# An attention kernel's probability blocks, turned by VectorE in 32x32 squares that DMAs then put in place

## The chip, the cores and the metric

The kernel runs on one core of a Trainium2 chip. The metric is device time in microseconds (us), the median of several executions. A core has five engines that run their own instruction streams and meet at semaphores: TensorE (PE in the profile, with PEld for its weight loads), VectorE (DVE), ScalarE (ACT), GpSimd (POOL) and SyncE (SP), which here does nothing but issue DMAs. The DMAs themselves run on 16 DMA engines.

## The reference, cut to what matters

A layer norm, an attention layer and a residual, then a layer norm, a mixture-of-experts block and a residual. Four batches of 1,024 tokens with 128 features; 16 query heads of width 64 share 4 key/value heads; everything is float32.

```python
q = _apply_rope(q, cos, sin)
k = _apply_rope(k, cos, sin)
scores = jnp.einsum('bkgqd,bkpd->bkgqp', qg, k) * scale
...
scores = jnp.where(causal, scores, jnp.float32(-1e+30))
probs = jax.nn.softmax(scores, axis=-1)
out = jnp.einsum('bkgqp,bkpd->bkgqd', probs, v).reshape(b, H, s, D)
out = out.transpose(0, 2, 1, 3).reshape(b, s, H * D)
return out @ Wo
```

## The kernel before

Attention is cut into 128 steps: 4 batches (b) of 4 key/value heads (g) of 8 steps (s). A step handles two heads (h = 0, 1) and two tiles of 128 query rows, a "big" one that sees 5 to 8 key tiles and a "small" one that sees 4 to 1, so that each step has 18 blocks of 128x128 probabilities. I call the 8 steps of one g a group; a hardware loop runs the groups in the middle of a batch. All buffers and semaphores are laid out by hand: each engine's program is written out in order, and a wait_ge holds up everything behind it on that engine.

What a step does, for step s, in the order of PE's program (`step`, L545):

- `score_rows` (L473) makes the scores in the PSUM banks rows[0] and rows[1], the big tile first. Each score is three matmul passes (high and low parts of q and k), and one more with a triangle of -1e30 (L495).
- DVE takes the row maxima (L1160), ACT the exponentials with their sums (L783), into probs.
- `turn_probs` (L497) transposes the 18 probability blocks of the step before on PE, and two blocks with the inverse sums, four at a time into three PSUM banks in turn (MOVES = 5 groups of four). ACT copies two of the groups (L792), DVE three (L1174), to probsT.
- `outputs` (L520) multiplies the values with probsT of the step two before, and DVE scales the result by the inverse sums (L1188). POOL spreads these (L1006).
- The small tile's scores go to the same two banks as the big tile's, so they are made after the big exponentials and after the outputs of an older step.
- In 6 of 8 steps PE projects a part of q or k for later (L434 to L436). Its rotation goes over ACT (L762), a pair of DMAs from SP that swap even and odd partitions (L340), POOL (L1017, L997, L1022), ACT's high part (L771) and DVE's low part (L1152).

SP also copies keys to a second buffer (kk, kl), values and slabs of the weights, 18 DMAs in a group of 8 steps. At the edges of a batch the output projection, the value projection and layer norms are added. After step 127 comes the mixture of experts, which the change leaves alone but for one or two semaphore counts.

Of the kernel before, what the change touches and what calls it, by code (L numbers as in the profile page):

```python
# [34 lines left out]
MOVES = 5  # L35
BY_ACT, BY_DVE = (0, 4), (1, 2, 3)
# [32 lines left out]
def moves(n):  # L69

    mixed = (2 * (n + 1) + 3) // 4 * 4
    firsts = [*range(mixed, BLOCKS - 2, 4), *range(0, mixed, 4), BLOCKS - 2]
    assert len(firsts) == MOVES
    return [(q, min(q + 4, BLOCKS)) for q in firsts]


def groups_first(s, last):

    return 4 if s % STEPS_P == 0 else 2 if s == STEPS_G - 1 or s == 2 and not last else 3


def item_of(n, q):

    for item, (big, h) in enumerate(((1, 0), (1, 1), (0, 0), (0, 1))):
        if block_at(n, big, h) <= q < block_at(n, big, h) + widths(n)[big]:
            return item
# [38 lines left out]
def build(nc, io, out):  # L125
    with ExitStack() as ctx:
# [43 lines left out]
        probs = sb("probs", [128, 2, BLOCKS * 128])  # L170
        probsT = sb("probsT", [128, 2, (BLOCKS + 2) * 128])
# [8 lines left out]
        flat = probs[:, :, :].rearrange("p a t -> p (a t)")  # L180
        ninth = [flat[:, n * HALF:n * HALF + HALF] for n in range(9)]
# [20 lines left out]
        def w_pair(part, k):  # L202
# [15 lines left out]
        turn_bank = [bank(f"turn{i}") for i in range(2)]  # L218
        o_out, proj_bank = bank("o_out"), bank("proj_bank")
        ring = [*turn_bank, proj_bank]  # L220
# [20 lines left out]
        turn_full, kept_act, kept_dve, pv_done, o_kept = map(sem, (  # L241
            "turn_full", "kept_act", "kept_dve", "pv_done", "o_kept"))
# [31 lines left out]

        def turn_kept(eng, sigma, j):

            if j in BY_ACT:
                eng.wait_ge(kept_act, len(BY_ACT) * sigma + BY_ACT.index(j) + 1 + len(BY_ACT))
            else:
                eng.wait_ge(kept_dve, len(BY_DVE) * sigma + BY_DVE.index(j) + 1 + len(BY_DVE))  # L280
# [18 lines left out]
        def _(sp):  # L299
# [59 lines left out]
            def step(b, g, s, last):  # L359

                if s == 0:
                    copy_keys(b, g)
# [15 lines left out]
            def batch(b):  # L378

                steps(sp, b, lambda g, s, last, depth: step(b, g, s, last))  # L380
# [13 lines left out]
            for b in range(B):  # L394
                batch(b)
            def spread_weights(n):
# [3 lines left out]
                if n == 0:  # L400
                    sp.wait_ge(pv_done, STEPS_B * B + 2)
# [25 lines left out]
        def _(pe):  # L427
            mm = nc.tensor.matmul
            pe.sem_inc(pv_done, 2)
            pe.sem_inc(turn_full, 2 * MOVES)  # L430
# [42 lines left out]
            def score_rows(b, g, s, big):  # L473
# [12 lines left out]
                parts = [(HALF, max(tile + 128, HALF + 256)), (0, HALF)] if big else [(0, max(tile + 128, 256))]  # L486
                for first, end in parts:
                    pe.wait_ge(exp_done, 4 * sigma + (6 if not big else 2 if first else 4))
                    for n_pass, (q, k) in enumerate(((qh, kk), (ql, kk), (qh, kl))):
                        for h in range(2):  # L490
                            half = slice(64 * h, 64 * h + 64)
                            mm(rows[h][:, first:end], q[p][half, tile:tile + 128], k[p][half, first:end],  # L492
                               start=n_pass == 0, stop=n_pass == 2 and not first <= tile < end)
                for h in range(2):
                    mm(rows[h][:, tile:tile + 128], identb, tri_q, start=False, stop=True).then_inc(rows_full, 1)  # L495

            def turn_probs(b, g, s, j, at_last=False):  # L497

                n = s % STEPS_P
                sigma = step_index(b, g, s)  # L500
                first, end = moves(n)[j]
                pe.wait_ge(exp_done, 4 * sigma + max(item_of(n, q) for q in range(first, end)) + 5)
                if j == 2:
                    if at_last and s == 2:
                        pe.wait_ge(x_split if b + 1 < B else x2_kept, 2 * b + 4 if b + 1 < B else 2)
                    elif not at_last or b + 1 < B:
                        pe.wait_ge(raw_kept, projected(b, g, s))
                else:
                    turn_kept(pe, *((sigma, j - 3) if j >= 3 else (sigma - 1, j + 3)))
# [3 lines left out]
                if j == MOVES - 1:  # L513
                    pe.wait_ge(sum_spread, sigma + 1)
                    for big in range(2):
                        inv = inv_wide[:, s % 2, 2 - 2 * big:4 - 2 * big, :].rearrange("p h d -> p (h d)")
                        ins = nc.tensor.transpose(ring[j % 3][:, 256 + 128 * big:384 + 128 * big], inv, ident)
                ins.then_inc(turn_full, 1)

            def outputs(b, g, s, first, end):  # L520
# [4 lines left out]
                if first == 0:  # L525
                    turn_kept(pe, sigma, MOVES - 2)
                    turn_kept(pe, sigma, MOVES - 1)
                    pe.wait_ge(o_kept, sigma + 1)
                    if n == 0:
                        pe.wait_ge(v_in[p], 16 * (b * HKV + g + 1))  # L530
                for t in range(first, min(end, big_w)):
                    for h in range(2):
                        q = block_at(n, 1, h) + t
                        if t < small_w:
                            gap = q - t - block_at(n, 0, h)
                            x = probsT[:, s % 2, :].rearrange("p (a t) -> p a t", t=128)[:, q - gap:q + 1:gap, :]
                            dst = o_out[64 * h:64 * h + 64, 0:256].rearrange("p (a t) -> p a t", t=128)
                        else:
                            x = probsT[:, s % 2, q * 128:q * 128 + 128]
                            dst = o_out[64 * h:64 * h + 64, 128:256]  # L540
                        ins = mm(dst, v_g[p][:, t, :], x, start=t == 0, stop=t == big_w - 1)  # L541
                if end >= big_w:
                    ins.then_inc(pv_done, 1)

            def step(b, g, s, last, depth):  # L545

                score_rows(b, g, s, 1)
                g1, s1 = earlier(g, s, 1)
                g2, s2 = earlier(g, s, 2)
                if depth > 0:  # L550
                    for j in range(groups_first(s, last)):
                        turn_probs(b, g1, s1, j, last and s > 2)
                if depth > 1:
                    outputs(b, g2, s2, 0, TILES)
                turns = last and s == 2
                if turns:
                    turn_kept(pe, step_index(b, g1, s1), 2)
                    turn_tokens(b + 1, 0, proj_bank)
                score_rows(b, g, s, 0)
                if depth > 0:  # L560
                    for j in range(groups_first(s, last), MOVES):
# [900 lines left out]
```

## Time and profile before

| | |
|---|---|
| median of 3 runs | 1370.66 us (1367.89 to 1370.94) |
| profiled execution, first to last instruction | 1366.6 us |
| PE busy | 1277.8 us, 93% |
| DVE busy | 953.2 us, 70% |
| ACT busy | 780.6 us, 57% |
| POOL busy | 465.0 us, 34% |
| DMA | 83.70 MB, mean 61 GB/s |

The profiled execution has no time of its own beside its span; the span lies 4.1 us under the median of the runs. Busy shares are means over stages with different limits, and SP's issuing of DMAs counts for no engine's busy time: it has to be read from SP's own timeline.

### The profile page before, as it was taken

The page shows a single profiled execution, that of the slowest core. Times are in us where ns is not written, and L with a number is a line of the kernel's source. Part 1 is how long each engine was busy: PE and PEld are TensorE (multiplying, and loading weights), DVE is VectorE, ACT ScalarE, POOL GpSimd, SP SyncE. Part 2 cuts the span into 40 slices and gives each one's busy share as a digit, 9 for nine tenths or more (in the row PEclk, how much of TensorE's full clock was granted, in tenths as well). Part 3 has the DMA queues.
Part 4 walks back from the last instruction along what each step waited for, and adds up shares of the span by engine and source line. Part 5 has one row for each costly group of instructions (what it writes and reads, how often), then busy time and mean ns, then how long its engine had stood idle before and what let it go on. Part 6 is the DMA issues. An engine that isn't in the chain of part 4 may idle for free.

```text
span 1366.6 us, 31148 instructions
## 1 busy us (share of the span) xinstructions
PE 1277.8 (93%) x10504; PEld 947.0 (69%) x10504; DVE 953.2 (70%) x1953; ACT 780.6 (57%) x1725; POOL 465.0 (34%) x481
## 2 busy tenths in 40 slices
PE   3999999999999999999999999999999899999996
PEld 2777777777777776877777768777777675656663
DVE  6677777765777778477777784777777556677655
ACT  3566666655666666466666664666666444444444
POOL 1243434322444334134334332334342113333332
PEclk8999999999999999999999999999999999999999
DMA  7111212221212110112111111121210011122210
GB/s 218 48 67 43 71 52 86 74 62 36 71 50 73 38 66 32 55 52 75 38 66 50 62 55 43 33 74 38 73 61 24 1 63 63 63 78 95 106 71 24
DMA packets 80452, 83.70 MB, mean 61 GB/s; under 512 B 40176, under 2 KB 62832, under 8 KB 79216
## 3 DMA queue, kind: packets, MB, share of 16 engines
q1 hardware_dynamic: 79168, 82.21, 17.8%
q8 instruction: 50, 0.82, 0.3%
q10 hardware_dynamic: 1200, 0.39, 0.1%
q14 instruction: 34, 0.28, 0.1%
HBM read 23.99 MB, written 2.23 MB: 19 GB/s over the span
## 4 chain that ended last, share of the span: by engine, by line
PE 69%; DVE 12%; ACT 8%; issue 7%; DMA 2%; POOL 1%; DVEq 0%; ACTq 0%; SPq 0%; POOLq 0%
PE rows L492 16%; PE o_out L541 15%; PE turn L511 10%; DVE neg_max L1160 3%; ACT probs L783 3%; PE rows L495 3%; PE proj_bank L511 3%; PE o_out L702 3%; DVE probsT L1174 2%; PE o_out L451 2%; PE rows L434 2%; PE rows L435 2%; PE rows L436 2%; PE proj_bank L451 2%; DMA turned<-raw 1%
## 5 line engine op out<-in xcount | busy, mean ns | idle before, releaser
L783 ACT ACTIVATE probs<-rows,neg_max 128x768 f32<-128x768 f32 (+7 forms) x512 | 375.4, 738 | 253.5 <-DVE neg_max L1160 248.8
L1160 DVE TENSOR_REDUCE neg_max<-rows 128x1 f32<-128x768 f32 (+7 forms) x512 | 363.0, 751 | 97.2 <-PE rows L495 96.1
L541 PE MATMUL o_out<-probsT,v_g 128*64 128x128 f32 (+1 forms) x3328 | 278.2, 317 | 0.7 <-DVE probsT L1174 0.7
L541 PEld LDWEIGHTS o_out<-probsT,v_g 128*64 128x64 f32 x3328 | 201.3, 137 | 68.2 <-issue 19.2
L511 PE MATMUL turn<-cf,probs 128*128 128x128 f32 x1792 | 246.6, 275 | 0.5 <-DVE probsT L1174 0.5
L792 ACT ACTIVATE probsT<-turn 128x512 f32<-128x512 f32 x256 | 153.1, 598 | 103.4 <-PE turn L511 99.6
L492 PE MATMUL rows<-kk,qh 64*128 64x512 f32 (+2 forms) x768 | 163.0, 420 | 50.3 <-ACT probs L783 20.7
L511 PEld LDWEIGHTS turn<-cf,probs 128*128 128x128 f32 x1792 | 194.0, 142 | 4.9 <-DVE probsT L1174 0.7
L1006 POOL COPY inv_wide<-inv_sum 128x256 f32<-128x256 f32 x128 | 52.6, 411 | 400.4 <-DVE inv_sum L1166 384.8
L1174 DVE COPY probsT<-turn 128x512 f32<-128x512 f32 x256 | 174.2, 680 | 1.2 <-PE turn L511 1.2
L492 PEld LDWEIGHTS rows<-kk,qh 64*128 64x128 f32 x768 | 72.6, 185 | 122.3 <-ACT probs L783 79.7
L997 POOL TENSOR_TENSOR turned<-turned,cf 128x512 f32<-128x512 f32 x92 | 100.7, 1094 | 149.6 <-DMA turned<-raw 149.5
L492 PE MATMUL rows<-kk,ql 64*128 64x512 f32 (+2 forms) x768 | 135.6, 347 | 0.0
L492 PE MATMUL rows<-kl,qh 64*128 64x512 f32 (+2 forms) x768 | 135.5, 346 | 0.0
L1017 POOL TENSOR_TENSOR roped<-raw,cf 128x512 f32<-128x512 f32 x92 | 100.8, 1095 | 85.7 <-ACT raw L762 85.7
L1022 POOL TENSOR_TENSOR roped<-roped,turned 128x512 f32<-128x512 f32 x92 | 117.5, 1277 | 13.3
L783 ACT ACTIVATION_READ_ACCUMULATOR probs<-rows,neg_max 128x1 f32 x512 | 100.4, 196 | 0.0
L941 ACT ACTIVATE probs<-rows 128x512 f32<-128x512 f32 x80 | 47.8, 598 | 88.3 <-PE rows L436 88.2
L1152 DVE TENSOR_TENSOR ql<-roped,qh 128x512 fp32r<-128x512 f32 x62 | 42.9, 692 | 75.8 <-ACT qh L771 75.8
L1188 DVE TENSOR_TENSOR attnT<-o_out,probsT 128x256 f32 (+1 forms) x128 | 54.2, 423 | 56.4 <-PE o_out L541 56.4
L434 PE MATMUL rows<-kk,w_qk 128*128 128x512 f32 x160 | 82.3, 515 | 10.8 <-DVE probs L1302 9.2
L1302 DVE TENSOR_TENSOR probs<-rows,probs 128x512 f32<-128x512 f32 x80 | 54.2, 686 | 48.8 <-ACT probs L941 48.5
(166 smaller groups left out, 1893.2 us busy)
## 6 DMA issues: line engine op xcount, KB each, us to landing
turned<-raw SPq DMA_DIRECT2D x188, 128.0 KB, 2.0
kk<-kk SPq DMA_DIRECT2D x16, 512.0 KB, 2.9
kl<-kl SPq DMA_DIRECT2D x16, 512.0 KB, 3.7
v_g<-v_all SPq DMA_DIRECT2D x32, 256.0 KB, 2.9
probsT<-scratch SPq DMA_DIRECT2D x4, 2048.0 KB, 7.5
attnT<-scratch SPq DMA_DIRECT2D x4, 2048.0 KB, 7.0
slab_a<-w_qk SPq DMA_DIRECT2D x15, 256.0 KB, 2.5
xm<-in_x SPq DMA_DIRECT2D x4, 512.0 KB, 5.2
```

Source lines behind the costliest of these rows:

```text
L434: mm(dst, w[0], x[0], start=True, stop=False)
L451: ins = mm(dst[:, t % 4 * 128:t % 4 * 128 + 128], attnT[:, s, t, :], w_o[:, s, :], start=(s == 0), stop=(s == NP - 1))
L492: mm(rows[h][:, first:end], q[p][half, tile:tile + 128], k[p][half, first:end], start=n_pass == 0, stop=n_pass == 2 and not first <= tile ...
L511: ins = nc.tensor.transpose(ring[j % 3][:, (q - first) * 128:(q - first) * 128 + 128], probs[:, s % 2, q * 128:q * 128 + 128], ident)
L541: ins = mm(dst, v_g[p][:, t, :], x, start=t == 0, stop=t == big_w - 1)
L783: A(probs[:, s % 2, q * 128:q * 128 + width], rows[h][:, 0:width], ACT.Exp, bias=neg_max[:, s % 2, item:item + 1], accum_out=exp_sum[:, s ...
L792: A(probsT[:, s % 2, first * 128:first * 128 + HALF], ring[j % 3][:, :], ACT.Copy).then_inc(kept_act, 1)
L997: P.tensor_tensor(turned[:, c, :], turned[:, c, :], cf[:, C_SIN + half_of(k) * HALF:C_SIN + half_of(k) * HALF + HALF], ALU.mult).then_inc( ...
L1017: P.tensor_tensor(roped[:, c, :], raw[:, k % 4, :], cf[:, C_COS + half_of(k) * HALF:C_COS + half_of(k) * HALF + HALF], ALU.mult).then_inc( ...
L1022: P.tensor_tensor(roped[:, c, :], roped[:, c, :], turned[:, c, :], ALU.add).then_inc(rope_sum, 1)
L1160: V.tensor_reduce(neg_max[:, s % 2, item:item + 1], rows[h][:, 0:width], AX_X, ALU.max, negate=True).then_inc(max_ready, 1)
L1174: V.tensor_copy(probsT[:, s % 2, first * 128:first * 128 + HALF], ring[j % 3][:, :]).then_inc(kept_dve, 1)
```

## The change

- PE transposes only the first two of the 18 blocks (BY_PE = 2) and the two with the inverse sums, in one bank (proj_bank), which ACT copies. Two transposes stand for the small tile of the first kind of step.
- The other 16 blocks (BY_DVE) are turned by DVE: `fold` does a 32x32 transpose of each square within its block, from probs to a buffer `folded`. That leaves the squares in the wrong partitions. SP issues 16 DMAs per step (`move_folds`), one for each pair (a, c) of the 4 groups of 32 partitions, each 32 partitions by 512 float32 (2,048 bytes), 64 KB. They put the squares in place in probsT.
- The small tile's scores have their own two banks (`small`), the former turn banks, so that PE makes them right behind the big tile's, and DVE takes their two maxima in one instruction.
- probs has one buffer instead of two: ACT's big exponentials wait until DVE has folded the step before.
- The low part of the rotation moves from DVE to POOL (`keep_low`).

```diff
+            def move_folds(b, g, s):
+
+                src, dst = (x.rearrange("p (c k i) -> p c k i", c=QUADS, i=QUAD) for x in (folded[s % 2], probsT[:, s % 2, :]))
+                sp.wait_ge(big_folded, 2 * step_index(b, g, s) + 2)
+                sp.sem_inc(spacer, 1)
+                if s % STEPS_P:
+                    sp.wait_ge(small_folded, small_folds(b, g, s))
+                    sp.sem_inc(spacer, 1)
+                sp.wait_ge(pv_done, step_index(b, g, s) + 1)
+                for a in range(QUADS):
+                    for c in range(QUADS):
+                        sp.dma_start(dst[QUAD * c:QUAD * c + QUAD, a, SLOTS - BY_DVE:SLOTS, :],
+                                     src[QUAD * a:QUAD * a + QUAD, c, :, :]).then_inc(fold_in[s % 2], 16)
...
             def step(b, g, s, last):
...
+                if depth > 0:
+                    move_folds(b, *earlier(g, s, 1))
                 if s == 0:
                     copy_keys(b, g)
...
-                for q in range(first, end):
-                    ins = nc.tensor.transpose(ring[j % 3][:, (q - first) * 128:(q - first) * 128 + 128],
-                                              probs[:, s % 2, q * 128:q * 128 + 128], ident)
+                for q in range(BY_PE):
+                    nc.tensor.transpose(proj_bank[:, q * 128:q * 128 + 128], probs[:, q * 128:q * 128 + 128], ident)
...
+            def fold(s, first, end):
+
+                dst = folded[s % 2].rearrange("p (c k i) -> p k c i", c=QUADS, i=QUAD)[:, first - BY_PE:end - BY_PE, :, :]
+                return V.transpose(dst, probs[:, first * 128:end * 128].rearrange("p (k c i) -> p k c i", c=QUADS, i=QUAD))
...
+            def fold_big(b, g, s):
...
+                    dve.wait_ge(fold_in[s % 2], fold_landed(b, g, s) - 16 * FOLD_DMAS)
+                for h in range(2):
+                    dve.wait_ge(exp_done, 4 * sigma + 5 + h)
+                    fold(s, block_at(n, 1, h), block_at(n, 1, h) + widths(n)[1]).then_inc(big_folded, 1)
...
             def outputs(b, g, s):
...
+                pe.wait_ge(turn_kept, sigma + 1)
+                pe.wait_ge(fold_in[s % 2], fold_landed(b, g, s))
+                pe.wait_ge(o_kept, sigma + 2)
...
             def step(b, g, s, last, depth):
...
                 score_rows(b, g, s, 1)
+                score_rows(b, g, s, 0)
...
+            def keep_low(b, g, k):
...
+                pool.wait_ge(rope_high, rope_index(b, g, k) + 1)
+                P.tensor_tensor(low[:, cols], roped[:, k % 2, :], high[:, cols], ALU.subtract).then_inc(rope_low, 1)
```

SP's queue over two steps inside the hardware loop (s = 5 and 6), before. DMA rows name destination and source; ISA and REGISTER_ALU rows work out the counts that waits use.

```order
L345 ISA
L347 ISA
L347 DMA v_g<-v_all 128x8x64
L336 REGISTER_ALU
L338 REGISTER_ALU
L340 DMA turned<-raw 64x512 x2
L336 REGISTER_ALU
L338 REGISTER_ALU
L340 DMA turned<-raw 64x512 x2
```

The same two steps in the changed kernel (probsT<-work are the folds' DMAs, L346).

```order
L338 ISA
L343 REGISTER_ALU
L346 DMA probsT<-work 32x512 x16
L352 ISA
L354 ISA
L354 DMA v_g<-v_all 128x8x64
L329 REGISTER_ALU
L331 REGISTER_ALU
L333 DMA turned<-raw 64x512 x2
L338 ISA
L341 ISA
L343 REGISTER_ALU
```

Sixteen issues now stand ahead of each step's own, and the next step's sixteen follow behind.

PE from the end of the big scores of a step (s = 3 of the loop) to the end of the outputs of the step two before, in the kernel before:

```order
L492 MATMUL rows<-kl,qh 128x512 x2
L495 MATMUL rows<-cb 128x128 x2
L502 REGISTER_ALU
L280 REGISTER_ALU
L511 MATMUL turn<-cf,probs 128x128 x4
L278 REGISTER_ALU
L511 MATMUL turn<-cf,probs 128x128 x4
L502 REGISTER_ALU
L511 MATMUL proj_bank<-cf,probs 128x128 x4
L541 MATMUL o_out<-probsT,v_g 64x256 x4
L541 MATMUL o_out<-probsT,v_g 64x128 x10
```

The same stretch of the changed kernel (work is the tensor that holds probs, small the small scores' banks):

```order
L503 MATMUL rows<-kl,qh 128x512 x2
L506 MATMUL rows<-cb 128x128 x2
L497 REGISTER_ALU
L503 MATMUL small<-kk,qh 128x512 x2
L503 MATMUL small<-kk,ql 128x512 x2
L503 MATMUL small<-kl,qh 128x512 x2
L506 MATMUL small<-cb 128x128 x2
L517 REGISTER_ALU
L519 MATMUL proj_bank<-cf,work 128x128 x2
L523 MATMUL proj_bank<-cf,inv_wide 128x128 x2
L545 MATMUL o_out<-probsT,v_g 64x256 x4
L545 MATMUL o_out<-probsT,v_g 64x128 x10
```

The small scores have moved ahead of the turning, of which two blocks and the two of the inverse sums are left; the outputs now follow a wait for the DMAs of SP.

## Rows read from the trace of the kernel before

**Rows 1.** Windows: length, busy us of PE, PEld, DVE, ACT, POOL, clock, DMA.

```profile
281.72:548.22 266.50, 257.16 (x2411) 198.19 (x2410) 192.39 (x372) 163.41 (x380) 96.31 (x104) 0.99 0.16 54
...
422.24:482.80 60.56, 59.14 (x565) 44.72 (x564) 45.22 (x78) 39.34 (x92) 23.97 (x26) 1.00 0.17 58
```

**Rows 2.** Chain that ended last, window 422 to 483: pieces (start, us, what).

```profile
429.79 0.88 PE turn L511 x8
...
431.10 2.10 PE o_out L541 x20
...
434.85 0.24 PE proj_bank L434
...
442.76 1.31 PE rows L492 x12
```

**Rows 3.** SP's own timeline in a group: start, us, line, DMAs issued.

```profile
422.24 0.47 SPq L323 DMA_DIRECT2D kk<-kk  x1
422.75 0.59 SPq L323 DMA_DIRECT2D kl<-kl  x1
429.58 1.10 SPq L340 DMA_DIRECT2D turned<-raw  x2
433.24 0.65 SPq L347 DMA_DIRECT2D v_g<-v_all  x1
...
438.70 0.65 SPq L323 DMA_DIRECT2D slab_a<-w_qk  x1
```

**Rows 4.** SP's timeline at the start: DMAs issued back to back.

```profile
15.04 2.45 SPq L387 DMA_DIRECT2D turned<-raw  x4
17.60 2.45 SPq L387 DMA_DIRECT2D probs<-raw  x4
...
27.40 1.85 SPq L391 DMA_DIRECT2D w_swi<-in_swi_w  x4
```

**Rows 5.** Single lines of SP: ns min/median/max, first and last start.

```profile
L340 SPq DMA_DIRECT2D turned<-raw x184: 464/503/1237, 37.7 to 1032.2; - x184
L399 SPq DMA_DIRECT2D scratch<-probs x8: 317/498/503, 1107.0 to 1321.4; - x8
L323 SPq FUSED_REGOPS  x24: 46/58/72, 51.2 to 973.5; - x24
```

**Rows 6.** DVE, ACT groups in 422.24 to 482.80: busy, mean ns, idle before.

```profile
L1174 DVE COPY probsT<-turn 128x512 f32<-128x512 f32 x16 | 10.9, 680 | 0.0
L1160 DVE TENSOR_REDUCE neg_max<-rows 128x1 f32<-128x1024 f32 x4 | 4.7, 1220 | 1.1 <-PE rows L495 1.0
L1160 DVE TENSOR_REDUCE neg_max<-rows 128x1 f32<-128x128 f32 x4 | 1.0, 280 | 0.0
L783 ACT ACTIVATE probs<-rows,neg_max 128x1024 f32<-128x1024 f32 (+7 forms) x32 | 23.5, 738 | 15.1 <-DVE neg_max L1160 14.8
L783 ACT ACTIVATION_READ_ACCUMULATOR probs<-rows,neg_max 128x1 f32 x32 | 6.3, 196 | 0.0
L792 ACT ACTIVATE probsT<-turn 128x512 f32<-128x512 f32 x16 | 9.6, 598 | 6.2 <-PE turn L511 6.2
```

**Rows 7.** DMA queue and issues of the whole run: KB, us to landing.

```profile
q1 hardware_dynamic: 79168, 82.21, 17.8%
turned<-raw SPq DMA_DIRECT2D x188, 128.0 KB, 2.0
```

**Rows 8.** PE timeline at a hand-over and after a long idle, with that window.

```profile
431.03 1.92 PEld L541 LDWEIGHTS o_out<-probsT,v_g 128*64 128x64 f32 x20 [0.17 <-ACT probsT L792]
...
542.38 0.71 PE L492 MATMUL rows<-kk,qh 64*128 64x512 f32 x2 [2.08 <-ACT probs L783]
542.88 0.63 PE L492 MATMUL rows<-kk,ql 64*128 64x512 f32 x2
...
542.30:545.50 3.20, 3.12 (x15) 0.53 0.00 0
```

**Rows 9.** POOL groups in the same group of steps.

```profile
L1022 POOL TENSOR_TENSOR roped<-roped,turned 128x512 f32<-128x512 f32 x6 | 7.6, 1275 | 0.9
```

More of the change, by code:

```diff
@@ L66, in block_at, with slot_of, small_folds, fold_landed @@
     return 2 * small_w + h * big_w if big else h * small_w
[L69 to L86, printed above, removed]
+def slot_of(q):
+    return q if q < BY_PE else q + 2
+def small_folds(b, g, s):
+    return (STEPS_P - 1) * ((b * HKV + g) * PAIRS + s // STEPS_P) + s % STEPS_P
+def fold_landed(b, g, s):
+    return 16 * FOLD_DMAS * ((b * HKV + g) * (STEPS_G // 2) + s // 2 + 1)
 def half_of(k):
@@ L485, in score_rows @@
                     pe.wait_ge(k_copied, 32 * (b * HKV + g + 2))
-                parts = [(HALF, max(tile + 128, HALF + 256)), (0, HALF)] if big else [(0, max(tile + 128, 256))]
-                for first, end in parts:
-                    pe.wait_ge(exp_done, 4 * sigma + (6 if not big else 2 if first else 4))
+                pe.wait_ge(exp_done, 4 * sigma + (2 if big else 4))
+                dst = rows if big else turn_bank
+                for first, end in [(HALF, max(tile + 128, HALF + 256)), (0, HALF)] if big else [(0, max(tile + 128, 256))]:
                     for n_pass, (q, k) in enumerate(((qh, kk), (ql, kk), (qh, kl))):
@@ L497, in turn_probs @@
-            def turn_probs(b, g, s, j, at_last=False):
-                n = s % STEPS_P
+                    mm(dst[h][:, tile:tile + 128], identb, tri_q, start=False, stop=True).then_inc(rows_full, 1)
+            def turn_probs(b, g, s, at_last):
                 sigma = step_index(b, g, s)
[L501 to L509, printed above, removed]
-                for q in range(first, end):
-                    ins = nc.tensor.transpose(ring[j % 3][:, (q - first) * 128:(q - first) * 128 + 128],
-                                              probs[:, s % 2, q * 128:q * 128 + 128], ident)
[L513 to L517, printed above, removed]
@@ L518, in turn_probs, with outputs @@
+                pe.wait_ge(sum_spread, sigma + 1)
+                for big in range(2):
+                    inv = inv_wide[:, s % 2, 2 - 2 * big:4 - 2 * big, :].rearrange("p h d -> p (h d)")
+                    ins = nc.tensor.transpose(proj_bank[:, (BY_PE + big) * 128:(BY_PE + big) * 128 + 128], inv, ident)
                 ins.then_inc(turn_full, 1)
-            def outputs(b, g, s, first, end):
+            def outputs(b, g, s):
                 p, n = s // STEPS_P, s % STEPS_P
@@ L542, in outputs @@
[L542 to L561, printed above, removed]
-                        turn_probs(b, g1, s1, j, last and s > 2)
-                    turn_kept(pe, step_index(b, g1, s1), 2)
-                if turns:
-                    pe.wait_ge(x_split if b + 1 < B else x2_kept, 2 * b + 3 if b + 1 < B else 1)
-                    turn_tokens(b + 1, 1, proj_bank)
-                first = isinstance(g, int) and g == 0 and b > 0
-                if first and s == 1:
-                    pe.wait_ge(o_kept, step_index(b, 0, 0) + 1)
```

266 lines of the change are left out of this document (127 added, 139 removed).

## The prediction

> **What bounds the kernel now.** I read the windows first. A group of 8 steps takes 60.56 us, and PE is busy for 59.14 of them; DVE is busy for 45.22, ACT for 39.34, POOL for 23.97 [rows 1]. So PE is the bound, with 1.4 us idle in a group. The chain of waits over the same stretch stays on PE nearly all the time, and shows what a piece costs when the pieces follow each other: 8 transposes take 0.88 us, 0.11 each; the outputs of a step 2.10; a projection has three passes of 0.24; twelve passes of scores take 1.31 [rows 2]. A group holds 8 x 20 = 160 transposes, 17.6 us. A batch of four groups takes 266.50 us, thus 24.3 more than four times 60.56; that is the edge of a batch, where PE has 257.16 - 4 x 59.14 = 20.6 us more to do [rows 1].
>
> Last I read what no busy share shows, SP's own timeline. Each DMA holds SP's queue while it is issued: 0.47 and 0.59 us for the two key copies, 1.10 for a pair of swaps, 0.65 for values and 0.65 for a slab [rows 3]. A group has two key copies, six pairs of swaps, two loads of values and two of slabs: 0.47 + 0.59 + 6 x 1.10 + 4 x 0.65 = 10.3 us of 60.56. SP has been idle for five sixths of the time, and that is why it cost nothing.
>
> **What the change takes away.** PE loses 16 of 20 transposes per step, 16 x 0.11 = 1.76 us, thus 14.1 in a group: 59.14 becomes 45.0, or 5.6 per step. DVE loses 24 copies of 0.68 us in a group [rows 6], 16.3, and six low parts, which I put at 0.69 each since they have a copy's size, 4.1: 24.8 us are left, 3.1 per step. ACT loses one copy of 0.60 per step. Early small scores take a wait from PE: it need no longer hold them behind the big exponentials.
>
> **What it adds on DVE and POOL.** The trace has no 32x32 transpose. Per step 16 x 128 = 2,048 elements per partition pass. From below: a maximum over 1,024 elements takes 1.22 us and one over 128 takes 0.28, so 1.05 ns per element and 0.15 fixed [rows 6]; three instructions then take 2.6 us. From above: a copy of 512 takes 0.68, four of them 2.7. I take 2.7, since a fold writes as much as it reads, like the copy. DVE has then 3.1 + 2.7 = 5.8 us per step. The fold would have to cost 7.9 before DVE bound the step that I forecast. POOL gets six low parts of 1.1 to 1.3 us each in a group (its 512-column sum takes 1.275 [rows 9]), 24.0 + 7.7 = 31.7 us. Both fit under any period at issue here, so I add nothing.
>
> The Trainium skill (VectorE: DVE Perf Modes, "The three transpose paths") gives VectorE 311 ns for the squares of one 128x128 block in bf16, against 0.17 for a block by the rows above. By it the folds would take 5.0 us per step, DVE 8.1, a group 65 us, and the kernel about 1440 us if nothing else bound it; no row here shows the operation.
>
> **What it adds on SP: the term that decides.** 16 DMAs per step, 128 in a group, each issued by SP, in order, ahead of the step's own DMAs. What does one issue take? The nearest rows are swaps: also SBUF to SBUF, one run of 2,048 bytes per partition, 64 partitions where the folds have 32. Eight of them back to back start at 15.04 and end at 20.05, 0.626 each [rows 4]. In pairs, the first takes 0.464 [rows 5], so the second 1.10 - 0.46 - 0.04 = 0.60. The number of partitions does not seem to matter: the second key copy, with 128 partitions and twice the bytes in each, takes 0.59 as well [rows 3]. From below: four loads from HBM take 1.85, thus 0.463 each [rows 4], and the cheapest issue of 32 partitions to HBM takes 0.317 [rows 5], 0.36 with the gap of 0.04 that stands between issues. From above: 0.60 + 0.04 = 0.64. I take 0.60, by the row that shares both ends and the shape of the run, a little less for half the partitions.
>
> The waits ahead of the folds cost SP register instructions, three a step at 0.058 [rows 5], 1.4 in a group. So SP needs 128 x 0.60 + 10.3 + 1.4 = 88.5 us in a group, 11.06 per step, where the group takes 60.56 now. **SP becomes the bound**, and PE has 5.4 us of 11.06 idle. The issue time from which this decides is (60.56 - 11.7) / 128 = 0.382 us.
>
> Does SP also wait? Behind the folds of step s-1 stand the step's swaps, the key copies and the values. The folds of a step wait for DVE's folding and for the outputs two steps further back. The loop that closes through all engines runs over three steps: issues 9.6, landing 2.0 as the swaps show [rows 7], outputs 2.1, projection 0.7, big scores 1.3, one maximum 1.2, four exponentials with their sums 29.8 / 8 = 3.7 [rows 6], ACT's copy 0.6, the small fold 0.7, ten hand-overs of 0.17 [rows 8] 1.7: 23.6 us, 7.9 per step. That is under 11.06, so SP finds its inputs ready. A swap waits for raw, which comes after the outputs, themselves waiting for the folds issued one step earlier: landing 2.0, outputs 2.1, projection 0.7, copy 0.6, two hand-overs, 5.7 us, while SP is busy for 9.6 with the next folds. POOL's chain behind a swap (2.0 + three operations of 1.1 to 1.3 + ACT's high part 0.6) takes about 6.2, also less than a step.
>
> **Sum.** Per group 88.5 - 60.56 = 27.9 us more, 16 groups, +447. At the three inner edges of batches the extra work of PE, 20.6, meets 4 steps with 5.4 us idle each, 21.6; but it comes in a chain over ACT and DVE, so I let half of the 24.3 be hidden, 12 x 3 = 36. The rest of the run (before the first step, after the last) is unchanged. 1366.6 + 447 - 36 = 1778 for the span; the runs' median lies 4.1 above the profiled span, thus, rounded, **1780 us**.
>
> **Rivals.**
> A, the forecast: SP's issues bind, at 0.50 to 0.64 each. 0.50 gives 75.7 per group and 1577 us; 0.64 with nothing hidden at the edges gives 93.6 and 1899. Chance 0.68.
> B, half as many partitions make an issue cheaper, 0.39 to 0.50, as the HBM loads at 0.463 hint: 0.45 gives 69.3 per group and about 1475 us. Against it: the key copy with twice the partitions is no dearer. Chance 0.12.
> C, SP binds and something comes on top. PE's granted clock: after 2.08 us idle at 540 the next window shows 0.53, the lower of its two levels (1.2 GHz), and a pair of passes takes 0.63 us where it takes 0.40 else [rows 8]. With 5.4 us idle per step this will come often. But 5.6 x 1.6 = 9.0 is still under 11.06, so by itself it is hidden; it must meet a fold dearer than 7.9 us, or slow landings, to make SP wait. One microsecond of waiting per step is +128: 1908. Transfers alone are not it: 82.21 MB took 17.8% of 1366.6 us [rows 7], 2.96 us per MB, so 1.05 MB per step takes 3.1 us of the 16 engines. Chance 0.11.
> D, faster: an issue takes 0.36, as the cheapest 32-partition one. SP then needs 57.8 per group, and the loop of the exponentials (3.7, ACT's copy 0.6, the first maximum 1.0, the small fold and the inverse 0.7, six hand-overs 1.0) 7.0 per step, 56. The group takes 57.8, the kernel 16 x 2.8 = 44 less: about 1325. It decides below 0.382 us per issue. For it: the cheapest of the eight 32-partition issues took 0.317. Against it: their median is 0.498, and they write to HBM, in the stage after attention [rows 5]. Chance 0.07; 0.02 more that it lands on 0.38 and nothing is seen.
>
> The Trainium skill (DMA: Bandwidth & Descriptors, "Anatomy of one DMA — SWDGE (gpsimd) path") puts the sequencer's dispatch at about 50 ns and says that most of a DMA's fixed cost is its completion, for GpSimd's path. If that held for SP, 16 issues would cost 0.8 us and D would be sure; SP's rows, none under 0.317 us, speak against it.
>
> **How the numbers follow.** A measurement of this kernel tells about 0.3%, 4 us, from no change. Slower: A, B, C, 0.91. Faster: D, 0.07. Same: 0.02. The range 1500 to 1900 holds A to its ends and the upper part of B; outside are D, the lower part of B, and most of C, 2 in 10. A alone has 1577 to 1899.
>
> **What would show it.** Right: SP's timeline with 16 issues in a row at 0.60 each and almost no idle; a group (kk to kk) near 88 us; PE waiting for a DMA (probsT<-work) ahead of the outputs in each step; PE busy for some 45 us in a group if the clock stays, more if it falls; DVE near 46 us. Wrong: SP idle ahead of the folds (then the chain through DVE and ACT binds, and the time of a fold is to be read first); issues near 0.45 or 0.36; swaps landing much later than 2.0 us, which would say that transfers queue.

## The result, and the profile after

| | before | after |
|---|---|---|
| median of 4 runs | 1369.28 us (1367.10 to 1370.94) | 1921.53 us (1921.00 to 1925.56) |
| ratio | | 1.404, 95% interval 1.4018 to 1.4062 |
| profiled execution | 1366.6 us | 1919.3 us |

The kernel became 40% slower. The forecast of a clear loss, and of SP's issues as its cause, held; the number, 1780 us with a range of 1500 to 1900, was too low by 141 us.

The page of the changed kernel, parts 1, 3 and 4 (engines, DMA queue, chain that ended last by engine and by line), with two of its groups and two of its DMA issues:

```profile
PE 1308.6 (68%) x8456; PEld 897.9 (47%) x8456; DVE 953.7 (50%) x1701; ACT 708.4 (37%) x1597; POOL 574.8 (30%) x573
...
q1 hardware_dynamic: 177472, 216.56, 42.2%
...
SPq 61%; PE 19%; issue 10%; DVE 6%; ACT 4%; DMA 1%; POOL 0%; POOLq 0%; ACTq 0%; DVEq 0%
...
L545 PE MATMUL o_out<-probsT,v_g 128*64 128x128 f32 (+1 forms) x3328 | 482.4, 473 | 536.5 <-DMA probsT<-work 257.4
...
L1157 DVE STREAM_TRANSPOSE work<-work 128x768 f32<-128x768 f32 (+5 forms) x352 | 317.6, 930 | 378.7 <-DMA probsT<-work 368.0
...
probsT<-work SPq DMA_DIRECT2D x2048, 64.0 KB, 2.0
turned<-raw SPq DMA_DIRECT2D x188, 128.0 KB, 2.1
```

No engine is busy for more than 68% of the span. The chain lies on SPq, SP's queue, for 61% of it, an entry that had no weight before. A swap lands after 2.1 us, 2.0 before [rows 7]: transfers do not queue. The windows show the same; the columns are those of [rows 1], for two groups of 8 steps and for four groups with one edge of a batch among them. The group from 641.70 is the one that answers to 422.24 to 482.80 in the kernel before, the third of the second batch; the one from 740.00 is the last of that batch and has part of the edge's work:

```profile
641.70:740.00 98.30, 61.88 (x434) 41.72 (x434) 44.72 (x62) 34.63 (x84) 31.27 (x32) 0.77 0.47 122
740.00:837.63 97.63, 63.59 (x452) 44.89 (x452) 52.31 (x108) 38.12 (x92) 31.07 (x32) 0.79 0.46 120
543.60:945.75 402.15, 263.20 (x1896) 184.30 (x1896) 193.15 (x308) 145.66 (x349) 124.75 (x128) 0.79 0.46 119
```

A group in the middle of a batch takes 98.3 us where it took 60.56. SP's timeline over it, to be held against [rows 3] (start, us, line, DMAs issued; the rows left out are of the same kinds):

```profile
641.70 0.51 SPq L316 DMA_DIRECT2D kk<-kk  x1
642.25 0.60 SPq L316 DMA_DIRECT2D kl<-kl  x1
643.03 1.90 SPq L333 DMA_DIRECT2D turned<-raw  x2
645.19 10.34 SPq L346 DMA_DIRECT2D probsT<-work  x16
655.65 0.70 SPq L354 DMA_DIRECT2D v_g<-v_all  x1
656.55 1.16 SPq L333 DMA_DIRECT2D turned<-raw  x2
658.56 10.07 SPq L346 DMA_DIRECT2D probsT<-work  x16
668.87 0.71 SPq L316 DMA_DIRECT2D slab_a<-w_qk  x1
669.81 0.68 SPq L316 DMA_DIRECT2D slab_b<-w_qk  x1
670.90 10.08 SPq L346 DMA_DIRECT2D probsT<-work  x16
...
719.32 20.46 SPq L346 DMA_DIRECT2D probsT<-work  x32
740.00 0.51 SPq L316 DMA_DIRECT2D kk<-kk  x1
```

SP goes from one DMA to the next. The pauses between the kinds, such as the 0.85 us from 657.71 to 658.56, are its own short register and semaphore instructions: the chain of waits stays on SP there. Its own waits and the durations of one issue (ns min/median/max), which answer to [rows 5], say the same:

```profile
SPq L330 <- ACT raw L754: 22.0, 4, 7.6
...
L346 SPq DMA_DIRECT2D probsT<-work x2048: 507/591/1973, 36.5 to 1632.5; - x187
```

Four waits for raw in the whole of attention, 22 us. In the group from 740.00, beside an edge, the chain also leaves SP (start, us, what):

```profile
751.69 0.59 SPq L346
752.32 0.59 SPq L346
752.96 2.01 DMA probsT<-work
754.99 0.97 DVE work L1157
```

The last fold of a step lands, DVE fills the buffer that this sets free, and SP issues the next sixteen at 756.09. It lost little by that, since it had values and a pair of swaps to issue until 755.73.

### The profile page after: what moved, and what is told of

It reads as the page before. It is cut to its first block, busy times and chain, and to the rows that moved or that the text cites. A ratio compares the mean times of both kernels' runs of the same rounds, so it can differ in the third digit from the quotient of the medians.

```text
span 1919.3 us, 27681 instructions
## 1 busy us (share of the span) xinstructions
PE 1308.6 (68%) x8456; PEld 897.9 (47%) x8456; DVE 953.7 (50%) x1701; ACT 708.4 (37%) x1597; POOL 574.8 (30%) x573
## 3 DMA queue, kind: packets, MB, share of 16 engines
q1 hardware_dynamic: 177472, 216.56, 42.2%
## 4 chain that ended last, share of the span: by engine, by line
SPq 61%; PE 19%; issue 10%; DVE 6%; ACT 4%; DMA 1%; POOL 0%; POOLq 0%; ACTq 0%; DVEq 0%
SPq L346 53%; SPq L333 4%; PE o_out L545 4%; PE o_out L695 2%; PE o_out L462 1%; PE rows L445 1%; ACT work L780 1%; SPq L316 1%; PE rows L446 1%; PE rows L447 1%; PE rows L503 1%; PE proj_bank L462 1%; DMA probsT<-work 1%; DVE neg_max L1143 1%; SPq L354 1%
## 5 line engine op out<-in xcount | busy, mean ns | idle before, releaser
L545 PE MATMUL o_out<-probsT,v_g 128*64 128x128 f32 (+1 forms) x3328 | 482.4, 473 | 536.5 <-DMA probsT<-work 257.4
L545 PEld LDWEIGHTS o_out<-probsT,v_g 128*64 128x64 f32 x3328 | 342.7, 211 | 662.5 <-issue 467.4
L1157 DVE STREAM_TRANSPOSE work<-work 128x768 f32<-128x768 f32 (+5 forms) x352 | 317.6, 930 | 378.7 <-DMA probsT<-work 368.0
L1143 DVE TENSOR_REDUCE neg_max<-rows 128x1 f32<-128x1024 f32 (+3 forms) x256 | 249.8, 1017 | 200.6 <-PE rows L506 200.5
L780 ACT ACTIVATE work<-rows,neg_max 128x1024 f32<-128x1024 f32 (+3 forms) x256 | 242.5, 951 | 248.6 <-DVE neg_max L1143 248.6
L780 ACT ACTIVATE work<-small,neg_max 128x128 f32<-128x128 f32 (+3 forms) x256 | 133.4, 536 | 0.0
L1019 POOL TENSOR_TENSOR roped<-raw,cf 128x512 f32<-128x512 f32 x92 | 100.6, 1094 | 17.8 <-ACT raw L754 17.8
L1146 DVE TENSOR_REDUCE neg_max<-small 128x2 f32<-128x256 f32 (+3 forms) x128 | 104.0, 813 | 0.0
L998 POOL TENSOR_TENSOR ql<-roped,qh 128x512 fp32r<-128x512 f32 x62 | 79.2, 1278 | 46.3 <-ACT qh L763 46.3
L695 PE MATMUL o_out<-work,w_exp 128*128 128x512 f32 x160 | 82.5, 599 | 1.3 <-POOL work L1040 1.3
L790 ACT ACTIVATE probsT<-proj_bank 128x512 f32<-128x512 f32 x128 | 75.7, 591 | 12.3 <-PE proj_bank L523 12.3
```

Source lines behind the costliest of these rows:

```text
L545: ins = mm(dst.rearrange("p (k c i) -> p k c i", c=QUADS, i=QUAD), v_g[p][:, t, :], x, start=t == 0, stop=t == big_w - 1)
L695: mm(y_bank[:, :], w_exp[:, 2, items[i], :], gu[q % GU_RING], start=(i == 0), stop=(i == NI - 1)).then_inc(ex_y, 1)
L780: A(probs[:, q * 128:q * 128 + width], (rows if big else turn_bank)[h][:, 0:width], ACT.Exp, bias=neg_max[:, s % 2, item:item + 1], accum_ ...
L1019: P.tensor_tensor(roped[:, c, :], raw[:, k % 4, :], cf[:, C_COS + half_of(k) * HALF:C_COS + half_of(k) * HALF + HALF], ALU.mult).then_inc( ...
L1143: V.tensor_reduce(neg_max[:, s % 2, h:h + 1], rows[h][:, 0:big_w * 128], AX_X, ALU.max, negate=True).then_inc(max_ready, 1)
L1146: V.tensor_reduce(neg_max[:, s % 2, 2:4], small[:, :, 0:small_w * 128], AX_X, ALU.max, negate=True).then_inc(max_ready, 1)
```

## The experiments

Each ratio is to the kernel before on the same chip. "Left out" means that squares are not placed where they belong, so that the time alone counts.

| run | issues of SP / ACT / POOL per step | us | ratio, 95% interval |
|---|---|---|---|
| changed kernel | 16 / 0 / 0 | 1921.53 | 1.404 [1.4018, 1.4062] |
| e1_four, placing left out | 4 / 0 / 0 | 1234.95 | 0.9006 [0.8991, 0.9021] |
| e2_eight, placing left out | 8 / 0 / 0 | 1320.56 | 0.9631 [0.9607, 0.9656] |
| e3_halfbytes, half the blocks left out | 16 / 0 / 0 | 1923.11 | 1.4026 [1.3998, 1.4054] |
| e5_twelve, a quarter left out | 12 / 0 / 0 | 1610.92 | 1.1762 [1.1731, 1.1792] |
| e9_lowdve | 16 / 0 / 0 | 1919.82 | 1.4007 [1.3979, 1.4035] |
| e4_act8 | 8 / 8 / 0 | 1909.00 | 1.3912 [1.3889, 1.3935] |
| e6_act4 | 12 / 4 / 0 | 1633.11 | 1.1924 [1.1894, 1.1954] |
| e7_pool4 | 12 / 0 / 4 | 1617.52 | 1.1810 [1.1781, 1.1839] |
| e8_mix | 8 / 4 / 4 | 1500.83 | 1.0988 [1.0918, 1.1058] |
| e10_early | 8 / 2 / 6 | 1520.41 | 1.1104 [1.1067, 1.1140] |
| e11_early_low | 8 / 2 / 6 | 1466.93 | 1.0692 [1.0653, 1.0732] |
| e12_nine | 9 / 0 / 7 | 1456.07 | 1.0626 [1.0608, 1.0643] |
| e13_four_placed | 4 / 0 / 0 | 1364.03 | 0.9955 [0.9930, 0.9979] |
| e14_four_low | 4 / 0 / 0 | 1403.16 | 1.0239 [1.0216, 1.0263] |
| e15_exp_order | 4 / 0 / 0 | 1334.52 | 0.9736 [0.9711, 0.9761] |

### Number of issues or bytes: e1, e2, e3, e5

The same 1 MB per step in 4 DMAs of 128 partitions (e1), in 8 of 64 (e2); 16 DMAs of half the bytes (e3); 12 of the 16 DMAs (e5).

```diff
+++ e1_four
+                    sp.dma_start(dst[:, a, SLOTS - BY_DVE:SLOTS, :], src[:, a, :, :]).then_inc(fold_in[s % 2], 16)
+++ e2_eight
+                    for c in range(2):
+                        sp.dma_start(dst[64 * c:64 * c + 64, a, SLOTS - BY_DVE:SLOTS, :],
+                                     src[64 * c:64 * c + 64, a, :, :]).then_inc(fold_in[s % 2], 16)
+++ e3_halfbytes
+                        sp.dma_start(dst[QUAD * c:QUAD * c + QUAD, a, SLOTS - BY_DVE:SLOTS - BY_DVE // 2, :],
+                                     src[QUAD * a:QUAD * a + QUAD, c, 0:BY_DVE // 2, :]).then_inc(fold_in[s % 2], 16)
+++ e5_twelve
-                    for c in range(QUADS):
+                    for c in range(3):
```

> The changed kernel with the same bytes moved per step by 4 DMAs of 128 partitions by 2,048 bytes in place of 16 of 32 partitions; the squares stay in their own partitions, so the placing is left out. Theory (SP's issue time binds, and an issue costs the same whatever its partitions): 32 issues of 0.64 us and 14 us of SP's other work are 35 us in a group of 8 steps, SP no longer binds, and a group falls from 98 us to the 56 to 63 of the loop through ACT, DVE and PE: 1250 to 1360 us in all. Rival (the transfers, their landing or the lower PE clock bind): the same 1 MB per step, so little changes, over 1750 us. Second rival (an issue costs by the partition): 32 issues of 2.4 us, 1920 us.

> The changed kernel with the same bytes moved per step by 8 DMAs of 64 partitions by 2,048 bytes; the squares are not put in their places, so the placing is left out. Theory (SP's issue time binds): 64 issues of 0.64 and 14 us more are 55 us in a group, under or at the loop of the other engines: 1250 to 1380 us. Rival (transfers or landing bind): over 1750 us. Rival (cost by the partition): 1920 us.

> The changed kernel with its 16 DMAs per step, each moving half the bytes (32 partitions by 1,024 bytes); the second half of the blocks is left out of the placing, and DVE clears probsT once at the start. Theory (an issue has a fixed price): 1921 us plus the 5 us of the clearing, within 15. Rival (bytes or transfers bind): a group loses up to half of its fold time, 1550 to 1650 us.

> The changed kernel with 12 of its 16 fold DMAs per step (the quarter that goes to partitions 96 to 127 is left out, and DVE clears probsT once at the start). Theory (SP's issues bind from 8 per step on, each at the same price): on the line through 1320.6 us at 8 and 1921.5 us at 16, 75.1 us per DMA and step, thus 1621 us, within 15. Rival (the price of an issue grows with the number in a row, so that the line is bent): off it by over 30 us.

Half the bytes changed nothing, 1923.11 against 1921.53 us, and twelve issues came out within 11 us of the 1621 expected; in e3 the DMA queue's share fell from 42.2% to 26.8%. The number of issues decided: from 16 to 12 it is 310.6 us less, from 12 to 8 290.4, thus 78 and 73 us for each DMA of a step. 128 steps by an issue and its gap, 10.07 / 16 = 0.63 us, would make 81; the slope lies under that because SP binds less and less alone: it has 61% of the chain with 16, 56% with 12, 38% with 8. With four, SP is off the chain, and the kernel is faster than the 1250 to 1360 that I had expected. Page of e1, chain and SP's folds (ns min/median/max), and its window of one group:

```profile
PE 49%; DVE 13%; ACT 10%; issue 9%; POOL 9%; DMA 8%; SPq 2%; ACTq 1%; POOLq 0%; DVEq 0%
...
L345 SPq DMA_DIRECT2D probsT<-work x512: 464/602/2200, 37.0 to 944.3; - x171
...
558.79:607.81 49.02, 45.30 (x430) 30.99 (x427) 42.94 (x62) 34.95 (x85) 31.35 (x32) 1.00 0.68 244
```

An issue of 128 partitions takes 0.602 us, one of 32 partitions 0.591: here neither partitions nor bytes matter to it. And the group, the shortest of the run (the others in the middle of a batch take up to 54.3 us), shows the rest of the change alone, at the full clock: PE busy for 45.30 us instead of 59.14 [rows 1], and a group of 49.02. So folding on DVE would be worth 10% of the time if the placing cost no more than these four plain DMAs.

### The third part of the change alone: e9

```diff
-                pool.wait_ge(rope_high, rope_index(b, g, k) + 1)
-                P.tensor_tensor(low[:, cols], roped[:, k % 2, :], high[:, cols], ALU.subtract).then_inc(rope_low, 1)
+                dve.wait_ge(rope_high, rope_index(b, g, k) + 1)
+                V.tensor_tensor(low[:, cols], roped[:, k % 2, :], high[:, cols], ALU.subtract).then_inc(rope_low, 1)
```

> The changed kernel with the rotation's low part back on VectorE; nothing is left out. Theory (SyncE's 128 issues a group of 8 steps bound it, VectorE and GpSimd have room): 1921 us, within 5. Rival (GpSimd's longer step makes the rotation or the swaps late): faster by 10 us or more.

1919.82 us, as expected: while SP binds, where the low part is made costs nothing.

### Shared out over other queues: e4, e6, e7, e8

All 16 DMAs are issued, a part of them by ACT or POOL. In e4 ACT issues eight right behind its big exponentials; in e6 to e8 ACT or POOL issue theirs at the end of their step.

```diff
+            def move_some(b, g, s):
...
+                act.wait_ge(pv_done, step_index(b, g, s) + 1)
+                for a in range(QUADS):
+                    for c in range(2):
+                        act.dma_start(dst[QUAD * c:QUAD * c + QUAD, a, SLOTS - BY_DVE:SLOTS, :],
+                                      src[QUAD * a:QUAD * a + QUAD, c, :, :]).then_inc(fold_in[s % 2], 16)
```

> The changed kernel, complete, with 8 of the 16 fold DMAs of each step issued by ACT behind its big exponentials, 8 by SP. Theory (issue time binds): SP needs 64 x 0.65 + 14 = 56 us in a group, ACT 35 busy + 64 x 0.65 = 76, so ACT binds at 76 to 84 us in a group, 1570 to 1700 us in all. Rival (the 16 DMA engines, the landing or PE's clock bind, whoever issues): over 1850 us.

> The changed kernel, complete, 12 of the fold DMAs issued by SP and 4 by ACT at the end of its step, behind the exponentials and copies. Theory (where ACT issues is what cost time in the run with 8 on ACT: its issues stood between the exponentials and the copy that PE's projection waits for): now SP binds with 12, 1621 us, within 20. Rival (ACT's issuing slows everything wherever it stands, or both queues share one generator of descriptors): 1750 us or more.

> The changed kernel, complete, 12 of the fold DMAs issued by SP and 4 by GpSimd at the end of its step, on semaphores of their own. Theory: SP binds with 12, 1621 us, within 20, as long as one issue on GpSimd takes under 1.5 us. Rival (an issue on GpSimd takes 2 us or more, or holds up its rotation work so that swaps and projections come late): over 1700 us.

> The changed kernel, complete, with 8 fold DMAs per step issued by SP, 4 by ACT and 4 by GpSimd, each at the end of its step. Theory (SP's issue time is the bound): SP is back at 8, ACT at 4.4 busy + 2.6 = 7.0 us per step, GpSimd at 3.9 + 4 issues; 1320 to 1450 us, perhaps under the 1370 of the kernel before. Rival (the queues share what makes descriptors, so the sum of 16 counts): 1850 us or more.

My expectation for e4 fell: 1909 us, the time that I had given the rival. But the rival's cause is not it: the folds land after 2.0 us from SP and 2.1 from ACT. Chain, waits (us in total, times, longest) and the issues of e4:

```profile
PE 37%; ACTq 30%; ACT 12%; DVE 11%; issue 9%; DMA 0%; POOL 0%; POOLq 0%; DVEq 0%; SPq 0%
...
ACT probsT L799 <- issue: 537.4, 118, 6.1
...
PE proj_bank L445 <- ACT probsT L799: 384.7, 88, 7.7
...
SPq L330 <- ACT raw L754: 540.2, 92, 23.4
...
L789 ACTq DMA_DIRECT2D probsT<-work x1024: 514/613/2074, 42.2 to 1622.3; - x171
```

SP now waits for 540 us; the eight issues, 0.613 each, stand in ACT's queue ahead of its copy of the turned blocks, and PE waits for that copy before it projects and makes the next scores. The issues were no longer the bound of a queue, but a piece of the loop through all engines. e6 and e7, with SP at 12, came out on SP's line again (1633 and 1618 against 1611 with twelve alone, SP at 55% and 54% of the chain), so where ACT issues is what had cost the time in e4, and the queues hardly pay for each other's issues. e8, SP at 8, missed the 1320 to 1450 that I had expected; its four runs spread from 1489 to 1513:

```profile
PE 48%; DMA 14%; ACTq 10%; issue 9%; DVE 8%; ACT 5%; POOL 5%; SPq 1%; POOLq 0%; DVEq 0%
...
PE o_out L553 <- DMA probsT<-work: 137.5, 65, 4.3
```

SP is off the chain, and what ends PE's wait is often the landing of folds. That these are the late ones of ACT, whose issues are 9% of the chain, and not POOL's is my reading; no run has the one without the other.

### Issued early by POOL: e10, e11, e12

POOL issues its share behind the spreading of the sums and ahead of its rotation; e11 and e12 give the low part back to DVE.

```diff
+                for a, c in PAIRS_AC[10:16]:
+                    P.dma_start(dst[QUAD * c:QUAD * c + QUAD, a, SLOTS - BY_DVE:SLOTS, :],
+                                  src[QUAD * a:QUAD * a + QUAD, c, :, :]).then_inc(fold_sw[s % 2], 16)
```

> All 16 placing DMAs a step, 8 issued by SyncE, 6 by GpSimd right behind the sums and ahead of its rotation work, 2 by ScalarE at the end of its step; nothing is left out. Theory (issues shared out so that no queue needs over 7 us a step, and placed early enough): SyncE 8 x 0.65 + 1.7 = 6.9 us a step, GpSimd 3.9 + 6 x 0.5 = 6.9, TensorE 5.6 at the high clock: 1320 to 1450 us. Rival (the rotation and the swaps behind GpSimd's issues come late, or ScalarE's two issues do): 1480 us or more.

> The kernel of e10 with the rotation's low part on VectorE; nothing is left out. Theory: GpSimd's step falls from 6.9 to about 6.0 us, so if GpSimd's length held e10 up, this one is faster by up to 0.9 x 128 = 115 us (1310 to 1430 us). If ScalarE's late issues or SyncE's did, it is within 1% of e10.

> All 16 placing DMAs a step, 9 by SyncE, 7 by GpSimd right behind the sums, none by ScalarE, the rotation's low part on VectorE; nothing is left out. Theory by SyncE's line: 9 x 0.59 us x 128 on the line of the runs with 8, 12 and 16 issues gives 1390 to 1420 us. Rival (ScalarE's late issues were what held e10 and e11): it is faster than those two in spite of SyncE's ninth issue. Rival (GpSimd's issues make the rotation late): 1480 us or more.

The rival took e10: 1520 us. Its chain and POOL's issues, a group of the page (busy, mean ns, idle before):

```profile
PE 35%; POOL 23%; DVE 11%; issue 11%; DMA 9%; ACT 4%; SPq 4%; ACTq 2%; POOLq 1%; DVEq 0%
...
L1035 POOL DMA_DIRECT2D probsT<-work x768 | 380.6, 502 | 58.7 <-issue 30.9
```

Giving the low part back took 53 us off (e11), so POOL's length had been part of the bound, but not the 115 us that I had allowed it. e12 is 11 us faster still, though SP issues a ninth and POOL a seventh: ACT's late pair had cost something. But 1456 is above the 1390 to 1420 expected and lies 63 us above SP's line (1320.6 + 72.6 = 1393), and all of these are slower than before. Sharing the issues out moves the cost into queues that other work stands in; it does not take it away.

### Four issues with the placing: e13, e14, e15

All the DMAs so far name their target as one range of partitions in ascending order. If square c of a block holds every fourth key (4i + c) in place of keys 32c + i, then the four squares of a query quarter belong, in the order (i, c), on partitions 0 to 127, and one DMA places them.

```diff
+                    sp.dma_start(dst[:, a, SLOTS - BY_DVE:SLOTS, :], src[QUAD * a:QUAD * a + QUAD, :, :, :]).then_inc(fold_in[s % 2], 16)
...
-                return V.transpose(dst, probs[:, first * 128:end * 128].rearrange("p (k c i) -> p k c i", c=QUADS, i=QUAD))
+                return V.transpose(dst, probs[:, first * 128:end * 128].rearrange("p (k i c) -> p k c i", c=QUADS, i=QUAD))
```

e14 is e13 with the low part on DVE. In e15 ACT does the reordering for the big blocks, as it reads the scores for their exponential, and DVE reads them without a step:

```diff
+                    if big:
+                        dst = dst.rearrange("p (k c i) -> p k c i", c=QUADS, i=QUAD)
+                        src = src.rearrange("p (k i c) -> p k c i", c=QUADS, i=QUAD)
+                    A(dst, src, ACT.Exp,
```

> Complete, with 4 placing DMAs a step: the squares take every fourth key of a block (the transpose reads its input 4 elements apart), so that the four squares of a query quarter land on partitions 4i to 4i+3 and one DMA places them all. Theory (only the number of issues bound the changed kernel): SyncE needs 4 x 0.65 + 1.7 = 4.3 us a step, and the kernel runs as the one with four DMAs that left the placing out: 1235 us, 1215 to 1270, faster than before. Rival (the scattered source of 32 partitions or the strided read of the transpose is dear): VectorE's transposes over 3 us a step or the DMAs' landing over 4 us, 1300 us or more.

> The kernel of e13 with the rotation's low part on VectorE; nothing is left out. It tells what the third part of the change is worth where SyncE no longer bounds. Theory (loop of VectorE's maxima and transposes near the path; 0.7 us more of VectorE in 92 of the steps and as much as 1.3 us less of GpSimd): slower than e13 by 10 to 60 us. Rival (GpSimd's chain of rotation, swap and low part is what holds TensorE): faster than e13 by 10 us or more.

> Complete, with 4 placing DMAs a step as in e13, but ScalarE reads the scores of the big blocks 4 elements apart as it takes their exponential, so that VectorE's big transposes read without a step again; the small blocks' transposes keep the strided read. Theory (in e13 the strided read of the transposes, 2.03 instead of 1.22 us for 1,024 columns, made VectorE the bound): big transposes back at 1.2 us for 1,024 columns, VectorE 0.8 x 2 x 13/16, some 1.3 us a step shorter, and the kernel at 1235 to 1300 us. Rival (the DMAs' landing, 4.7 us in e13 against 2.5 without the placing, is the bound): 1320 us or more. Rival (ScalarE's strided read is as dear): exponentials over 1.4 us for 1,024 columns, 1300 us or more.

e13, complete, runs in 1364 us: 0.45% under the kernel before, hardly a gain, and 129 us above e1, as its rival had it (transposes or landing dear). The form with 1,024 columns of DVE's transpose (busy, mean ns) and the folds' landing (KB, us), in e1, with one row of SP's timeline (four issues in a row), and then in e13:

```profile
L1155 DVE STREAM_TRANSPOSE work<-work 128x1024 f32<-128x1024 f32 x64 | 75.6, 1219 | 0.0
...
581.56 2.41 SPq L345 DMA_DIRECT2D probsT<-work  x4
...
probsT<-work SPq DMA_DIRECT2D x512, 256.0 KB, 2.5
```

```profile
L1155 DVE STREAM_TRANSPOSE work<-work 128x1024 f32<-128x1024 f32 x64 | 127.1, 2029 | 1.7 <-DMA probsT<-work 1.7
...
probsT<-work SPq DMA_DIRECT2D x512, 256.0 KB, 4.7
...
624.24:683.15 58.91, 49.66 (x428) 33.84 (x424) 55.59 (x63) 34.74 (x85) 31.12 (x32) 0.92 0.84 204
```

DVE is busy for 55.59 of 58.91 us, and I took it for the bound. The low part on DVE cost 39 us in e14, as expected, where it cost nothing in e9. e15 takes load off DVE. Its rows, again with one of SP's timeline:

```profile
L1159 DVE STREAM_TRANSPOSE work<-work 128x1024 f32<-128x1024 f32 x64 | 75.7, 1221 | 4.3 <-DMA probsT<-work 4.1
...
L782 ACT ACTIVATE work<-rows,neg_max 128x1024 f32<-128x1024 f32 x64 | 71.1, 1113 | 68.9 <-DVE neg_max L1145 68.9
...
L345 SPq DMA_DIRECT2D probsT<-work x512: 542/881/2475, 36.3 to 1043.8; - x171
...
645.36 4.12 SPq L345 DMA_DIRECT2D probsT<-work  x4
...
probsT<-work SPq DMA_DIRECT2D x512, 256.0 KB, 4.7
...
610.05:669.51 59.46, 47.82 (x430) 33.14 (x432) 45.92 (x63) 34.67 (x86) 31.14 (x32) 0.97 0.82 201
```

ACT's exponential takes 1.113 us with the step as without. The kernel runs in 1334.52 us, 0.9736 of before [0.9711, 0.9761]: the fastest complete version, faster than both. But that is the range of the rival (landing binds, 1320 or more), not the 1235 to 1300 of the theory: the big transposes are back at 1.22 us, and the time is not back with them.

The groups tell where the 30 us came from. In the middle of the batches a group takes 58.3 to 60.5 us in e13 and 57.5 to 61.8 in e15, 59 on the mean in both, though DVE has 9.7 us less to do in it. What became shorter are the first and last groups of a batch, where DVE has the layer norms as well: 66.43 us from 477.01 in e13, 61.96 from 471.03 in e15. So in the middle of a batch DVE alone was not the bound of e13. Another limit lay as high, and DVE lay so close under it that the low part showed (60.9 to 63.3 us a group in e14, with DVE busy for 59.7 of 63.3).

That other limit is probably the DMAs, in which e15 differs most from e1. They land after 4.7 us, not 2.5, the 16 DMA engines are busy for 82% of the group, not 68%, and an issue takes 0.881 at the median, not 0.602: four in a row hold SP for 4.12 us, in e1 for 2.41. The load on the DMA engines does not explain the dear issue by itself, since e2, with 84% in its group from 410.10 to 467.34, issues at 0.597; what e13 to e15 have alone is a source of 32 partitions for a target of 128. The small transposes, which still read with a step (DVE 45.92 us instead of 42.94), may have a part as well. None of this was tried by a run of its own, and how the 100 us between e15 and e1 divide is open.

## Why the prediction was right in its cause and wrong in its number

- **PE loses 14.1 us per group, 45.0 left.** Right: 45.30 in e1 at full clock. In the changed kernel PE is busy for 61.88 at a granted clock of 0.77, hidden behind SP, as rival C's working had said (72 at the lower level throughout; the 0.40 us of that working stands in no row of group 8, but PE's timeline at 546.94 has 0.39).
- **DVE: 2.7 us of folds per step, 5.8 in all.** Nearly: 317.6 / 128 = 2.48 us; DVE is busy for 44.72 to 52.31 in a group, and 42.94 in e1, where 46 stood. The lower bound, 2.6, was the better value. By these rows a block costs 317.6 / 2,048 = 0.155 us. The Trainium skill (VectorE: DVE Perf Modes, "The three transpose paths") gives 311 ns for a bf16 block; no run here has a bf16 transpose on DVE, and the float32 blocks took half of that.
- **POOL 31.7 us per group.** Right: 31.27.
- **SP becomes the bound, SP does not wait.** Right: 61% of the chain, hardly a wait in attention. Between e2 and e5 the time of the kernel before would be reached at 8 + (1370 - 1320.6) / 72.6 = 8.7 issues per step; both leave placing out, so this is an estimate.
- **The size of that term: 88.5 us per group. This is the step that failed.** SP needed 98.30 us in the group from 641.70 to 740.00. The 128 folds hold 81.1 of them instead of 76.8, 0.634 each instead of 0.60: the issue itself is 0.591 at the median, but 0.04 stands between two, which I had put into the upper bound (0.64) and left out of the value, although the nearest row, eight swaps back to back, stood at 0.626 with its gaps. SP's other DMAs hold 11.6 instead of 10.3, above all the first pair of swaps with 1.90 instead of 1.10. And 5.6 us lie between DMAs, where I had put 1.4 for three register instructions a step: SP has more of them, and gaps between them. Together 9.8 us per group: 4.3, 1.3 and 4.2. In 16 groups that is 157, less some 9 at the edges (below); the miss was 141, and the rest is not placed.
- **The range up to 1900** did not fail by the price of an issue: at 0.64 its top held 81.9 us for the folds, more than they took. It failed by the 11.7 us of SP's other work, which stood in every case as a fixed sum and came to 17.2. The time lies close to rival C's 1908, but not by C's mechanism: no wait of SP came on top in these groups.
- **The edges of batches.** Nearly: I let half of the 24.3 us per edge be hidden, so that 12 stay; the stretch from 543.60 to 945.75 takes 402.15, 9 more than four groups of 98.3, so 3 more were hidden.
- **Rival D, and a dispatch of 50 ns.** Wrong here: no fold's issue took under 0.507 us on SP. The Trainium skill (DMA: Bandwidth & Descriptors, "Anatomy of one DMA — SWDGE (gpsimd) path") gives about 50 ns for the dispatch on GpSimd's path; on POOL itself a whole issue took 0.502 us in e10, so the dispatch is not the price of an issue there either. The fixed cost of about 2 us that this section gives a DMA agrees in size with the landing, 2.0 us for 64 KB from SP and 2.2 from POOL in e7; how much of it is completion no trace here shows.

## What to carry to other kernels

Most DMAs here cost their issuing queue the same, 0.59 us with 0.04 behind it, with 32 to 128 partitions and with half or all the bytes; those of e13 to e15, from 32 partitions to 128, cost 0.80 to 0.90 at the median. Count issues per step on each queue, multiply by the length of the loop, and take the pitch from start to start, not the duration. Count also what the queue does between its DMAs: around the waits that was 5.6 us of a group of 98.3. And a unit that is busy for 94% of a stretch need not be its only bound: relieving DVE of 9.7 us a group left these groups as long as they were. Where a layout needs many small pieces, change which elements go together until one DMA places them (16 became 4 here), before spreading issues over other engines, whose own work then stands behind them. And let the reordering be done where a strided read costs nothing, as on ACT here.

## What the runs showed of the hardware

- One issue of an SBUF-to-SBUF DMA: SP 0.591 us for 32 partitions, 0.597 for 64 (e2), 0.602 for 128 (e1), 0.591 also with 1,024 instead of 2,048 bytes in each partition (e3); ACT 0.613 (e4); POOL 0.502 (e10). With a source of 32 partitions and a target of 128 it is 0.896 (e13), 0.804 (e14) and 0.881 (e15).
- DVE's 32x32 transpose of 1,024 float32 columns takes 1.22 us (e1), and 2.03 when it reads 4 elements apart (e13). ACT's exponential of 1,024 scores takes 1.11 us either way (e13, e15).
- The partitions of a transfer matter to the DMA engines. The same 216.5 MB took 49.4% of 1231.9 us in e1, 609 us of the 16 engines, with 128 partitions at both ends of the folds; 64.1% of 1321.2 in e2, 847 us, with 64; 42.2% of 1919.3 in the changed kernel, 810 us, with 32; and 64.4% of 1332.4 in e15, 858 us, with sources of 32. The kernel before, which has the other transfers without the folds, took 17.8% of 1366.6 [rows 7], 243 us; less these, the folds took 365 us with 128 partitions and 567 to 615 in the other three. The queue's rows of e1, e2 and e15:

```profile
q1 hardware_dynamic: 152896, 216.46, 49.4%
```

```profile
q1 hardware_dynamic: 161088, 216.49, 64.1%
```

```profile
q1 hardware_dynamic: 152896, 216.46, 64.4%
```

  The Trainium skill (SBUF — State Buffer, "Door 1: The DMA port swizzle (why `[64,N]` ≈ `[32,N]`)") says that a range of 64 partitions reaches no more of the DMA ports than one of 32 does, half of what 128 reach. The trace agrees in kind: 64 and 32 cost about the same here, 1.55 to 1.7 times what 128 cost for the folds alone.
